# Results of the last expert layer added onto the output rows by GpSimd scatters, output projection in plain fp32

### What is the reference?

```python
# x: (8, 256, 256) fp32, 2048 tokens of 256 features; 32 experts
def ffn(x, weight, scale, expert_masks, router_w):      # top 1 of 32 experts
    probs = softmax(einsum('bsd,ed->bse', x, router_w))
    top1_w, top1_idx = max(probs, -1), argmax(probs, -1)
    w = clip(round(weight / 0.5), -1, 1) * scale[:, None]
    for e in range(32):                                 # mask_e: 0/1, 256 x 256
        out = where(top1_idx == e, (x @ (w * mask_e).T) * top1_w, out)
    return out

def attn(x, Wv, Wg, bg, Wq, bq, Wo):                    # along the 256 tokens of a sequence
    store = (x @ Wv) * sigmoid(x @ Wg + bg) * sqrt(0.05)
    mem = scan(mem * 0.95 + store)
    return (mem * sigmoid(x @ Wq + bq) * sqrt(0.05)) @ Wo

x = x + 0.5 * ffn(layernorm(x), ...)
x = x + attn(layernorm(x), ...)
x = x + 0.5 * ffn(layernorm(x), ...)
```

### What was edited?

In the last layer each row that is scattered by expert is 260 values wide instead of 256: it carries its token's number and half its router weight. Before the last expert layer, `xt` is stored to the output. Each expert's product is scaled by VectorE with the scale and the row's weight, and GpSimd scatters it with an addition onto the output's rows, one scatter for each expert; empty slots carry an index outside the bounds. The second HBM round trip, the 16 gathers and the 16 additions of the last layer are gone. The output projection multiplies plain fp32 values (8 matmuls a group) where it had 24 of split values, and the rounding and the subtraction that made the split are gone; `load` has two buffers instead, and the experts' split rows have buffers of their own.

```diff
+    WIDE = D + 4
+    xs_dram = nc.dram_tensor("rows_by_expert", (E * P, WIDE), F32, kind="Internal").ap()
...
+        ring = sb("ring", [P, TILES, WIDE])
+        xf = sb("xf", [P, TILES, WIDE])
+        back_n, back_w = xf[:, :, D], xf[:, :, D + 1]
...
 # sync engine
             def load_rows(L, c):
-                if c >= SLOTS:
+                if c >= SLOTS and L == 0:
                     sp.wait_ge(xt_full, XT_EXP[L] + HALF * (c - SLOTS + 1))
+                if c >= SLOTS and L == 1:
+                    sp.wait_ge(y_out, PAIRS + HALF * (c - SLOTS + 1))
...
-                    send_results(L, c)
+                    if L == 0:
+                        send_results(L, c)
...
             sp.wait_ge(x1_done, TILES)
+            for g in range(GROUPS):
+                sp.wait_ge(x2_done, 2 * (g + 1))
+                sp.dma_start(out_rows[:, tiles(g), :], xt[:, tiles(g), :]).then_inc(stored, 16)
             sp.wait_ge(scattered, 2 * 16 * TILES)
...
             rounds(1)
-            for u in range(TILES // 2):
-                sp.wait_ge(out_done, 2 * (u + 1))
-                sp.dma_start(out_rows[:, pair(u), :], xt[:, pair(u), :]).then_inc(stored, 16)
-            sp.wait_ge(stored, 16 * (TILES // 2))
...
 # GpSimd
+                if L == 1:
+                    pool.wait_ge(half_done, g + 2)
                 for t in range(g * J, (g + 1) * J):
                     scatter_tile(t, scattered)
...
+            def give_back(e):
+                pool.wait_ge(back_done, e // CHUNK + 1)
+                pool.wait_ge(y_out, PAIRS + e // 2 + 1)
+                pool.indirect_dma_start(out_flat, bass.IndirectOffsetOnAxis(ap=back[:, e:e + 1], axis=0), ys[:, e % TILES, :],
+                                        None, bounds_check=TOKENS - 1, oob_is_err=False, compute_op=ALU.add
+                                        ).then_inc(taken[e % TILES], 16)
...
-            all_sent(1)
+            pool.wait_ge(stored, 16 * GROUPS)
+            for e in range(E):
+                give_back(e)
+            all_given_back(pool)
             rounds(1)
-            take(0, TILES)
...
-                if 0 <= i - 1 < GROUPS:
-                    split_load(i - 1)
...
 # VectorE
+            def tokens_of_chunk(c):
+                dve.wait_ge(skip_done, 2)
+                i = c % SLOTS
+                dve.wait_ge(xs_in[i], 16 * (CHUNKS // SLOTS + c // SLOTS + 1))
+                dve.scalar_tensor_tensor(out=back[:, c * CHUNK:(c + 1) * CHUNK], in0=xs[:, i * CHUNK:(i + 1) * CHUNK, D],
+                                         scalar=-1.0, in1=skip[:, 1:2].to_broadcast([P, CHUNK]), op0=ALU.mult,
+                                         op1=ALU.add).then_inc(back_done, 1)
...
 # scale_results, q is the pair
-                else:
-                    dve.wait_ge(y_sent[i], sent(L, i, 1))
+                elif L == 0:
+                    dve.wait_ge(y_sent[i], sent(L, i, 1))
+                else:
+                    for s in range(2):
+                        dve.wait_ge(taken[(2 * q + s) % TILES], 32)
...
+                if L == 1:
+                    for s in range(2):
+                        ins = dve.scalar_tensor_tensor(out=ys[:, 2 * m + s, :], in0=O[q % 2][:, s * D:(s + 1) * D],
+                                                       scalar=xs[:, 2 * m + s, D + 1:D + 2], in1=scale_b[:, :],
+                                                       op0=ALU.mult, op1=ALU.mult)
+                    ins.then_inc(y_out, 1)
+                    return
...
                 if i > 3:
+                    top_weights_group(i - 3)
                     number(1, i - 3)
-                    top_weights_group(i - 3)
...
             rounds(1)
-            for t in range(TILES):
-                add_ffn(1, t, out_done)
...
 # TensorE
             def out_project(g):
-                pe.wait_ge(ld_lo_done, KC * (g + 1))
+                pe.wait_ge(ld_done, KC * (g + 1))
...
-                            for a, (lx, wx) in enumerate(((load_hi, w_hi), (load_hi, w_lo), (load_lo, w_hi))):
-                                ins = pe.matmul(O[h][:, j * D:(j + 1) * D], lx[:, c, t], wx[:, 3, c, :],
-                                                start=(c == 0 and a == 0), stop=(c == KC - 1 and a == 2))
+                            ins = pe.matmul(O[h][:, j * D:(j + 1) * D], load[:, g % 2, c, t], w_out[:, c, :],
+                                            start=(c == 0), stop=(c == KC - 1))
```

More of the change, by code:

```diff
@@ L49, in macaron_block @@
     x_rows = x.rearrange("b s d -> (b s) d").rearrange("(t p) d -> p t d", p=P)
-    xs_dram = nc.dram_tensor("rows_by_expert", (E * P, D), F32, kind="Internal").ap()
+    WIDE = D + 4
+    xs_dram = nc.dram_tensor("rows_by_expert", (E * P, WIDE), F32, kind="Internal").ap()
     ys_dram = nc.dram_tensor("results_by_expert", (E * P, D), F32, kind="Internal").ap()
@@ L57, in macaron_block @@
     out_rows = out.rearrange("b s d -> (b s) d").rearrange("(t p) d -> p t d", p=P)
+    out_flat = out.rearrange("b s d -> (b s) d")
     LAST_ROW = E * P - 1
-    FILLS = E * D // (CHUNK * KC * D)
-    xs_fill = xs_dram.rearrange("(p c n) d -> p c (n d)", p=P, c=FILLS)
+    FILLS = 5
+    FILL = E * WIDE // FILLS
+    xs_fill = xs_dram.rearrange("r d -> (r d)").rearrange("(p c n) -> p c n", p=P, c=FILLS)
     with ExitStack() as ctx:
@@ L79, in macaron_block @@
         w_exp = sb("w_exp", [P, E, KC, D], F32R)
[L81 to L85, removed]
+        ring = sb("ring", [P, TILES, WIDE])
+        xf = sb("xf", [P, TILES, WIDE])
+        xs, ys, yt = ring, xf[:, :, 0:D], ring[:, :, 0:D]
+        back_n, back_w = xf[:, :, D], xf[:, :, D + 1]
+        xT = ring[:, :, :].rearrange("p t d -> p (t d)")[:, 0:TILES * D].rearrange("p (g k t) -> p g k t", g=GROUPS, k=KC)
         xt = sb("xt", [P, TILES, D])
@@ L92, in macaron_block @@
         low_max = sb("low_max", [P, 1])
-        w_hi = sb("w_hi", [P, 4, KC, D], F32R)
-        w_lo = sb("w_lo", [P, 4, KC, D], F32R)
+        w_hi = sb("w_hi", [P, 3, KC, D], F32R)
+        w_lo = sb("w_lo", [P, 3, KC, D], F32R)
+        w_out = sb("w_out", [P, KC, D])
         work = sb("work", [P, 4, KC, GT])
@@ L98, in macaron_block @@
         w_raw = work[:, 0:2].rearrange("p a k t -> p (a k t)").rearrange("p (w k d) -> p w k d", w=4, k=KC)
[L99 to L104, removed]
+        load = sb("load", [P, 2, KC, GT])
+        low_bits = load[:, 0].rearrange("p k t -> p (k t)").bitcast(BF16)
+        xs_hi = sb("xs_hi", [P, 2, 2 * KC * P], F32R)
+        xs_lo = sb("xs_lo", [P, 2, 2 * KC * P], F32R)
         mask_one = work[:, 2, 0].rearrange("p (k o) -> p k o", k=KC)
         x_one, y_one = work[:, 2, 1, 0:D], work[:, 2, 1, D:2 * D]
-        xs_one = load[:, 0, 0:KC * P].rearrange("p (k c) -> p k c", k=KC)
-        w_one = load[:, 1, 0:KC * D].rearrange("p (k o) -> p k o", k=KC)
+        xs_one = load[:, 0, 0, 0:KC * P].rearrange("p (k c) -> p k c", k=KC)
+        w_one = load[:, 0, 1, 0:KC * D].rearrange("p (k o) -> p k o", k=KC)
         w_nat = sb("w_nat", [P, KC, D])
@@ L121, in macaron_block @@
         iota_e = sb("iota_e", [P, E], I32)
+        iota_t = sb("iota_t", [P, TILES], I32)
+        back = sb("back", [P, E], U32)
+        skip = sb("skip", [P, 2])
         expert = sb("expert", [P, E], BF16)
@@ L173, in macaron_block @@
         fill_done, filled = sems("fill_done", "filled")
-        iota_done, ident_done, ones_f_done, below_done = sems("iota_done", "ident_done", "ones_f_done", "below_done")
+        iota_done, ones_f_done, shapes_done = sems("iota_done", "ones_f_done", "shapes_done")
         ones_done, consts_done, neg_half_done = sems("ones_done", "consts_done", "neg_half_done")
@@ L192, in macaron_block @@
         out_done, stored = sems("out_done", "stored")
+        clean_done, numbered, skip_done, back_done = sems("clean_done", "numbered", "skip_done", "back_done")
         x1_done, x2_done = sems("x1_done", "x2_done")
@@ L195, in macaron_block @@
         tg_done, tq_done, st_done, mem_done = sems("tg_done", "tq_done", "st_done", "mem_done")
-        ld_done, ld_hi_done, ld_lo_done, o_ready = sems("ld_done", "ld_hi_done", "ld_lo_done", "o_ready")
+        ld_done, o_ready = sems("ld_done", "o_ready")
         rd = [{s: sem(f"rounds{L}_{s}") for s in ("cur", "edge", "row", "scat", "xf", "row_free", "tile_free", "rows", "mask",
@@ L228, in sent, with all_given_back @@
             return 16 * ((CHUNKS // SLOTS + (i == SLOTS - 1)) * L + n)
+        def all_given_back(eng):
+            for t in range(TILES):
+                eng.wait_ge(taken[t], 16 * (1 + E // TILES))
         def rounds_needed(eng, L):
@@ L276, in rounds @@
                             sp.wait_ge(v["tile_free"], n + 1)
-                            sp.dma_start(x_one.unsqueeze(1), xs_tiles[:, bass.ds(e, 1), :]).then_inc(v["rows"], 16)
+                            sp.dma_start(x_one.unsqueeze(1), xs_tiles[:, bass.ds(e, 1), 0:D]).then_inc(v["rows"], 16)
```

(110 more changed lines are left out.)

### Where does the old version spend its time?

One profiled execution on the slowest core, in us unless ns is written; L12 is line 12 of the kernel. 1 busy time (PEld: TensorE's weight loads), 2 busy tenths in 40 slices (PEclk: granted clock), 3 DMA queues, 4 the chain that ended last, 5 costly groups with the idle time before them and its releaser, 6 DMA issues. The chain is left out here.

```text
span 253.6 us, 3034 instructions
## 1 busy us (share of the span) xinstructions
PE 154.6 (61%) x942; PEld 125.2 (49%) x942; DVE 165.6 (65%) x419; ACT 93.5 (37%) x159; POOL 88.0 (35%) x93
## 2 busy tenths in 40 slices
PE   3976730049999002898999999597603999910000
PEld 3432220039998001585788878485602999800000
DVE  6675387977888626699979799465501488812332
ACT  2462299933436003266567354315001133300000
POOL 1413757000000078864123236517550000017771
PEclk9996575555999755599999999777555599985555
DMA  6999999397995323220000001001228498544674
GB/s 188 343 425 365 422 425 417 133 323 297 283 289 175 128 77 87 87 83 0 0 4 0 0 4 70 14 0 70 100 83 281 136 298 286 183 146 123 189 208 143
DMA packets 26754, 43.64 MB, mean 172 GB/s; under 512 B 2288, under 2 KB 22896, under 8 KB 25072
## 3 DMA queue, kind: packets, MB, share of 16 engines
q1 hardware_dynamic: 23664, 35.04, 39.0%
q0 software_dynamic: 3072, 8.39, 10.6%
HBM read 24.55 MB, written 18.87 MB: 171 GB/s over the span
## 5 line engine op out<-in xcount | busy, mean ns | idle before, releaser
L337 POOL DMA_INDIRECT ring<-results_by_expert,row x32 | 32.3, 1011 | 92.0 <-issue 92.0
L989 PE MATMUL XT<-ident,ring 128*128 128x128 f32 x128 | 22.6, 310 | 29.4 <-DMA ring<-rows_by_expert 18.4
L1002 PE MATMUL O<-w_exp,load_hi 128*128 128x256 f32 x128 | 38.0, 327 | 2.0 <-DVE load_lo L699 1.8
L333 POOL DMA_INDIRECT rows_by_expert<-xf,row x32 | 31.7, 992 | 21.1 <-issue 8.5
L472 ACT CAST load_hi<-XT 128x512 fp32r<-128x512 f32 x32 | 18.8, 588 | 47.9 <-PE XT L989 47.9
L699 DVE TENSOR_TENSOR load_lo<-XT,load_hi 128x512 fp32r<-128x512 f32 x32 | 22.1, 691 | 19.6 <-ACT load_hi L472 19.2
L733 DVE SCALAR_TENSOR_TENSOR xt<-ring,half_w,xt 128x256 f32<-128x256 f32 x32 | 16.0, 506 | 28.7 <-DMA ring<-results_by_expert,row 28.7
L1002 PE MATMUL O<-w_exp,load_lo 128*128 128x256 f32 x128 | 34.2, 298 | 0.0
L989 PEld LDWEIGHTS XT<-ident,ring 128*128 128x128 f32 x128 | 17.3, 161 | 29.6 <-DMA ring<-rows_by_expert 18.5
L1002 PEld LDWEIGHTS O<-w_exp,load_hi 128*128 128x128 f32 x128 | 26.8, 210 | 6.1 <-DVE load_lo L699 4.1
L1002 PEld LDWEIGHTS O<-w_exp,load_lo 128*128 128x128 f32 x128 | 26.8, 209 | 0.0
(11 more groups left out here) (125 smaller groups left out, 321.7 us busy)
## 6 DMA issues: line engine op xcount, KB each, us to landing
w_mask<-in_masks_T SPq DMA_DIRECT2D x8, 1024.0 KB, 27.7
ring<-rows_by_expert SPq DMA_DIRECT2D x16, 512.0 KB, 5.0
results_by_expert<-xf SPq DMA_DIRECT2D x14, 512.0 KB, 3.3
rows_by_expert<-w_mask SPq DMA_DIRECT2D x4, 1024.0 KB, 13.7
xt<-in_x SPq DMA_DIRECT2D x4, 512.0 KB, 5.9
out_x<-xt SPq DMA_DIRECT2D x8, 256.0 KB, 2.8
work<-in_att_w SPq DMA_DIRECT2D x1, 1024.0 KB, 10.6
results_by_expert<-xf SPq DMA_DIRECT2D x4, 256.0 KB, 2.4
```

The source lines that it names most:

```text
L333: pool.indirect_dma_start(xs_dram, bass.IndirectOffsetOnAxis(ap=row[:, t:t + 1], axis=0), xf[:, t, :], None, bounds_check=LAST_ROW, oob_is ...
L337: pool.indirect_dma_start(yt[:, t, :], None, ys_dram, bass.IndirectOffsetOnAxis(ap=row[:, t:t + 1], axis=0), bounds_check=LAST_ROW, oob_is ...
L989: ins = pe.transpose(XT[b][:, at:at + P], xs[:, 2 * m + s, k * P:(k + 1) * P], ident[:, :])
L1002: ins = pe.matmul(O[b][:, s * D:(s + 1) * D], part[:, b, (s * KC + k) * P:(s * KC + k + 1) * P], w_exp[:, 2 * q + s, k, :], start=(k == 0 ...
```

### How long did it take before?

| | before |
| --- | --- |
| median of 3 runs | 256.06 us (253.81 to 256.6) |
| the profiled execution | 255.33 us, its span 253.6 us |
| TensorE matmuls busy | 154.6 us (61%) |
| VectorE busy | 165.6 us (65%) |
| ScalarE busy | 93.5 us (37%) |
| GpSimd busy | 88.0 us (35%) |
| mean granted TensorE clock | 0.764 of full |
| second expert layer, transposes to last scaling | about 194 to 223.5 us |
| gathers, additions and stores at the end | about 224 to 253.6 us |

### Faster or slower?

Run time went up by 3.8%.

The change makes the kernel slower: 265.17 us (264.17 to 266.11, 4 runs) against 255.74 us before (4 runs, one more than in the table of before), a ratio of 1.0379 with a 95% interval of 1.0306 to 1.0452.

The account below looks back on a forecast made before the run. The prediction took GpSimd's queue to bound the kernel's end: first scatter at 195.8 us, 41.6 us for 32 scatters and 3.2 us to land gave a 240.6 us span; timed runs about 2 us above it, 242.5 us, range 234 to 252.

Parts of the forecast that it names:

- I price a scatter like a gather, 1.30 us each with issue: Last expert layer, GpSimd's queue: 32 adding scatters at a gather's 1.00 us plus 0.30 us issue take 41.6 us.
- The span would end with the landing of the last scatter: End of the kernel: after the 32 scatters only 3.2 us to land follow, closing the span at 240.6 us.
- GpSimd sets the pace of the expert stage, and the result slots fill: Last expert stage: a pair costs GpSimd 2.6 us, TensorE 1.5 us, so the 16 result slots fill and the stage stretches.
- The output projection gives about 4 us, mostly the wait: Last group's output projection: TensorE's 2.48 us wait for GpSimd's subtraction mostly goes; plain products cost about as much; about 4 us.
- First scatter at 195.8 us: Start of the last layer's scatters: 199.3 us, less 4 for the projection, plus 0.5 for longer rows and earlier weights.
- The way to the other side: Last layer's scatters: each reads its destination first, taking 1.75 us of queue; 32 take 56 us, kernel 257 us; slower: 0.05.

### Why was the prediction wrong?

The main cause of the measured 265.2 us is the price of an adding scatter on GpSimd: 1.55 us of its own time, where a plain indirect DMA takes 0.98 us. With the 32 scatters made plain writes, the addition left out and nothing else changed, the kernel took 247.3 us, 17.9 us less; 32 x (1.546 - 0.976) is 18.2 us. The prediction was 242.5 us, from a span of 240.6; the measured span is 262.4 us. Of the 21.8 us between them, the scatters are 17.6 and a closing drain of GpSimd, which the sum lacked, 6.6; the scatters began 2.2 us earlier than predicted and landed 0.2 us faster.

- **"I price a scatter like a gather, 1.30 us each with issue."** This is the step that failed. An adding scatter costs 1.55 + 0.30 = 1.85 us, so 32 take 59.2 us and not 41.6. GpSimd ran them back to back, with at most 0.31 us between two. The gathers were the same kind of instruction, but not the same work: with the addition a scatter goes out as 144 packets, without it as 48, and the 64 indirect DMAs of the kernel before made 48 each (3072 in all). With every index inside the bounds and twice the bytes the adding scatter still took 1.55 us, so neither the empty slots nor the DMA engines set its time. The Trainium skill, "DMA: Bandwidth & Descriptors", section "SWDGE vs HWDGE vs iDMA", says that GpSimd computes the descriptors of its DMAs in software and that packets are preferably up to 4096 bytes. The 48 and 144 packets fit a plain scatter that packs several 1 KB rows into a packet and an adding one that does not. That the number of packets is what costs GpSimd the 0.57 us is argued from this and not shown by a run of its own.
- **The span would end with the landing of the last scatter.** This failed too, by a term that the sum did not have. GpSimd's last indirect DMA is followed by a closing drain of 6.60 us, also when the scatters are plain. Before, the drain ended 5.3 us after the last gather (248.05 to 253.3 us), beside the last additions and stores. After, GpSimd waits for its landings first, and the 6.60 us lie open at the end. With GpSimd's wait for its last landings taken out the kernel took 262.8 us, and the drain ended 6.6 us after the last scatter.
- **GpSimd sets the pace of the expert stage, and the result slots fill.** Right: the scalings wait for free slots from about 208 us on, TensorE slows from 210, and GpSimd runs alone from 226 to 252.6 us.
- **The output projection gives about 4 us, mostly the wait.** Right in kind, too small: with the projection changed alone the kernel was 6.1 us faster (250.1 against 256.2 us). The wait of TensorE for the subtraction was 3.1 us of it; 1.9 came from the last group's products, which no longer run at half the clock (3.55 against 5.50 us). At the full clock the plain products are no cheaper: 3.45 us a group, where 24 split ones spaced 0.12 us take 2.9. The Trainium skill, "FP8 and Floating Point Precision", section "TensorE Precision Notes", says that true fp32 takes four passes through the array; by that rule, taking one column a cycle, 8 products of 256 columns would take an estimated 8 x 4 x 256 / 2.4 GHz = 3.4 us, and the trace agrees with its 3.45.
- **First scatter at 195.8 us.** It came at 193.6. The first scaling began 6.8 us earlier than before (191.8 against 198.6 us), where the prediction had 3.5, and the scatter 1.8 us after that start instead of 0.7. From there: 193.6 + 32 x 1.85 = 252.8, plus 3 for the landing, plus 6.6 for the drain is 262.4 us, the measured span.
- **The way to the other side.** The rival, that an adding scatter takes 1.75 us of the queue because it reads its destination first, with 257 us, came nearest. Its size was close to the measured 1.85 us, and it lacked the drain as well. Its reason is not what the runs show: GpSimd's own time grew, and twice the bytes to read and write did not change it.

So the change is two changes of opposite sign: the projection gains 6.1 us, and the rest, mainly the exchange of the gathers for adding scatters, loses about 15 us on top of it (250.1 to 265.2 us). Even as plain writes at 0.98 us, which leave out the addition, the 32 scatters gain only 2.8 us more than the projection alone (247.3 against 250.1). There are twice as many of them as there were gathers, and the drain lies open behind them.

### What carries over to other kernels?

An adding scatter is not priced by the gather beside it: count GpSimd's time for that very form, times the number of calls, before moving work onto its queue; a queue that works in parallel still sets the end if its calls outlast the stage that feeds it. Look at what the engines do after their last visible instruction: GpSimd's closing drain is hidden only while other work still runs, so let GpSimd finish early, and let another engine wait for its DMAs (taking GpSimd's own wait out gave 2.4 us of 265.2). A wait in front of TensorE costs more than its length where the granted clock falls behind it: 3.1 us of waiting came with 1.9 us of slower products.

### What did the runs show of the hardware?

- An adding scatter of up to 128 rows of 1 KB took GpSimd 1.54 to 1.60 us, whether 64 indices on average or all 128 lay within the bounds; a plain one 0.97 to 0.98 us. They made 144 and 48 packets, and landed in 3.7 and 2.3 us (medians).
- GpSimd's drain at the end of the block ended 6.6 us after the later of its last scatter and its own last wait, in all four kernels that end with scatters; the drains of ScalarE and the sync engine took 7 or 8 ns. In the two kernels that end with gathers it ended 5.3 us after the last gather. Why it is 5.3 us there is open.
- At the granted clock of 1.00, 8 plain fp32 products of 256 columns took 3.45 us and 24 split ones 2.9 us; at 0.50 the 24 took 5.50 us.
